# Two top-2 expert layers: from all experts for all tokens to sorted blocks of 128 slots

## The diff under test

Sublayers 2 and 11 sort their tokens as sublayer 5 does, with two choices for each token: 2,048 rows are scattered into 23 blocks of 128 slots, every block belongs to one expert. A block is loaded into a ring of four tiles, transposed, run through its expert (gate and up side by side in one bank, 352 columns), transposed again and multiplied by the down weights; VectorE weighs the result, GpSimd scatters it to DRAM. At the end both rows of every token are fetched, added to x and normalized. A ring tile comes free when its block has been weighed (`back.weighed`). In sublayer 2 the shared expert runs as 12 dense units of 512 tokens, six ahead of the blocks and six behind them.

```diff
-            2: lambda pg, n: weighted_experts(pg, n, 8, 2, True, 17), 5: top1_experts,
-            11: lambda pg, n: weighted_experts(pg, n, 8, 2, False, 11)}
+            2: lambda pg, n: top2_experts(pg, n, True), 5: top1_experts,
+            11: lambda pg, n: top2_experts(pg, n, False)}
...
     def scatter(self, pool):
...
-        for r in range(B * T):
-            pool.indirect_dma_start(self.dram, bass.IndirectOffsetOnAxis(ap=self.place_u[:, r:r + 1], axis=0),
-                                    self.rows[:, r, :], None).then_inc(self.scattered, 16)
+        for k in range(self.top):
+            for r in range(B * T):
+                pool.indirect_dma_start(self.dram, bass.IndirectOffsetOnAxis(ap=self.place_u[:, k, r:r + 1], axis=0),
+                                        self.rows[k][:, r, :], None).then_inc(self.scattered, 16)
 
     def load(self, sp, xs, summed):
 
-        sp.wait_ge(self.scattered, 16 * B * T)
+        sp.wait_ge(self.scattered, 16 * self.top * B * T)
         for j in range(self.blocks):
             if j >= RING:
                 sp.wait_ge(summed.sem, j + 1 - RING)
...
+class Returned:
...
+    def weigh(self, dve, j, y, row):
...
+        if j >= 3:
+            dve.wait_ge(self.returned[j % 3], 16 * (j // 3))
+        nc.vector.tensor_copy(self.ids[:, j:j + 1], row[:, D:D + 1])
+        nc.vector.tensor_scalar(self.y[:, j % 3, :], y, row[:, D + 1:D + 2], None, ALU.mult).then_inc(self.weighed.sem, 1)
...
+    def fetch(self, sp, out):
+
+        for k in range(3):
+            sp.wait_ge(self.returned[k], 16 * len(range(k, self.blocks, 3)))
+        for b in range(B):
+            sp.dma_start(out[:, b, :, :, :], self.dram[2 * b * S:2 * (b + 1) * S, :].rearrange("(t p k) d -> p t k d", p=P, k=2))\
+                .then_inc(self.back[b], 16)
+
+
+def top2_experts(pg, n, shared):
...
+    E, N, tiles = 8, 23, 6
...
+        first, second = (range(0, tiles + 2), range(tiles, 2 * tiles + 2)) if shared else ((), ())
+        with nc.Block() as block:
+            prefetch(pg, block, n, lambda sp: (slots.load(sp, xs, back.weighed), back.fetch(sp, ys)))
...
+                def turn_x(j):
+                    pe.wait_ge(slots.loaded[j], 16)
+                    pe.wait_ge(xT_taken.sem, j)
+                    for k in range(KD):
+                        last = nc.tensor.transpose(x_bank[:, k * P:(k + 1) * P], xs[:, j % RING, k * P:(k + 1) * P], pg.c("ident"))
+                    last.then_inc(xT_full.sem, 1)
+
+                def gate_up(j):
+                    expert = pe.value_load(slots.owner_i[0:1, j:j + 1], min_val=0, max_val=E - 1)
+                    pe.wait_ge(xT_taken.sem, j + 1)
+                    if j >= 2:
+                        pe.wait_ge(hidden_ready.sem, j - 1)
+                    for k in range(KD):
+                        last = nc.tensor.matmul(gu_bank(j)[:, 0:2 * HID], xsT[:, j % 2, k, :], wgu[:, expert, k, :],
+                                                start=(k == 0), stop=(k == KD - 1))
+                    last.then_inc(gu_full.sem, 1)
+                    return expert
...
+                for s in first:
+                    if s == 3:
+                        slots.tensor(pe, pg.bank[7])
+                    shared_step(s, tiles)
...
+                pe.wait_ge(slots.owners_ready.sem, 1)
+                turn_x(0)
+                experts = {}
+                for s in range(N + 2):
+                    if s + 1 < N:
+                        turn_x(s + 1)
+                    if s < N:
+                        experts[s] = gate_up(s)
+                    if 0 <= s - 1 < N:
+                        turn_hidden(s - 1)
+                    if s - 2 >= 0:
+                        down(s - 2, experts[s - 2])
+                for s in second:
+                    shared_step(s, 2 * tiles)
...
+            @block.vector
...
+                for s in range(N + 2):
+                    if s < N:
...
+                        nc.vector.scalar_tensor_tensor(out=half[:, s % 2, :], in0=tanh[:, s % 2, :], scalar=1.0,
+                                                       in1=gu_bank(s)[:, 0:HID], op0=ALU.add, op1=ALU.mult)\
+                            .then_inc(half_ready.sem, 1)
...
+                        nc.vector.scalar_tensor_tensor(out=hidden[:, s % 2, 0:HID], in0=half[:, s % 2, :], scalar=0.5,
+                                                       in1=gu_bank(s)[:, HID:2 * HID], op0=ALU.mult, op1=ALU.mult)\
+                            .then_inc(hidden_ready.sem, 1)
+                    if s >= 2:
+                        dve.wait_ge(down_done.sem, s - 1)
+                        back.weigh(dve, s - 2, y_bank(s - 2)[:, 0:D], xs[:, (s - 2) % RING, :])
...
+                def sums(b):
+                    dve.wait_ge(back.back[b], 16)
+                    before = total[:, b, :, :] if shared else pg.x[:, b, :, :]
+                    nc.vector.tensor_tensor(total[:, b, :, :], before, ys[:, b, :, 0, :], ALU.add).then_inc(summed.sem, 1)
+                    dve.wait_ge(summed.sem, 2 * b + 1)
+                    nc.vector.tensor_tensor(total[:, b, :, :], total[:, b, :, :], ys[:, b, :, 1, :], ALU.add).then_inc(summed.sem, 1)
...
+                for b in range(B):
+                    sums(b)
+                    if b >= 1:
+                        result(b - 1)
+                result(B - 1)
```

More of the change, by code:

```diff
@@ L227, in layouts @@
     cat = lambda a: np.concatenate(list(a), axis=-1)
[L228 to L232, removed]
+    pad = lambda a, rows: np.concatenate([a, np.zeros((rows - a.shape[0], a.shape[1]), np.float32)])
+    both = lambda g, u: cat(ptile(np.concatenate([g[e], u[e]], axis=1)) for e in range(8))
+    L[2] = [("gate", ptile(np.concatenate([w["L0_ffn_gate_w"].T, w["L0_ffn_shared_gate_w"]], axis=1))),
+            ("gu", both(w["L0_ffn_w_gate"], w["L0_ffn_w_up"])), ("d", cat(ptile(pad(a, 2 * P)) for a in w["L0_ffn_w_down"])),
+            ("sg", hidden_tiles(w["L0_ffn_sw_gate"], 6 * P)), ("su", hidden_tiles(w["L0_ffn_sw_up"], 6 * P)),
+            ("sd", ptile(pad(w["L0_ffn_sw_down"], 6 * P)))] + slot_tables(23, 2)
     L[3] = [("w", ptile(w["L1_attn_W_qkvu"].T)), ("wo", ptile(w["L1_attn_W_out"].T)),
@@ L254, in layouts, with slot_tables @@
         + [("qcos", qcos), ("qsin", qsin)]
[L255 to L259, removed]
+    turned = lambda a: a.transpose(0, 2, 1)
+    L[11] = [("gate", ptile(w["L3_ffn_Wg"].T)), ("gu", both(turned(w["L3_ffn_W1"]), turned(w["L3_ffn_W2"]))),
+             ("d", cat(ptile(pad(a, 2 * P)) for a in turned(w["L3_ffn_W3"])))] + slot_tables(23, 2)
+    L[5] += slot_tables(11, 1)
     return consts, L, overflow
-def slot_tables(blocks):
+def slot_tables(blocks, top):
     p, f = np.arange(P), np.float32
     rows = lambda v: np.tile(v.astype(f), (P, 1))
-    pads = B * S + p[:, None] + P * np.arange(blocks)
+    pads = top * B * S + p[:, None] + P * np.arange(blocks)
     return [("upper", np.triu(np.ones((P, P), f), 1)), ("ones", np.ones((P, P), f)),
             ("edges", rows(P * np.arange(8))), ("blocks", rows(np.arange(blocks))),
-            ("tokens", (p[:, None] + P * np.arange(B * T)).astype(f)),
+            ("tokens", (np.arange(top)[None, :, None] + top * (p[:, None, None] + P * np.arange(B * T))).astype(f)),
             ("pads", np.stack([pads, 0 * pads], -1).astype(f))]
@@ L1312, in _ @@
                         end.norm_pieces(dve, B - 1)[3]()
[L1315 to L1414, removed]
@@ new lines, in choose, with choose_two @@
+        nc.vector.reciprocal(slots.rows[0][:, :, D + 1], self.total[:]).then_inc(slots.rows_ready.sem, 1)
+    def choose_two(self, dve, slots):
+        nc, E, R = self.nc, self.E, B * T
+        chain = Chain(self.route_steps, dve, 0)
+        dve.wait_ge(self.logits_taken.sem, 1)
+        l = self.logits[:, :, 0:E]
+        mine, other = over(l, 3, E), over(l, 2, E)
+        nc.vector.tensor_tensor(self.beats[:], other, mine, ALU.is_gt)
+        chain.step(nc.vector.tensor_tensor(self.ties[:], other, mine, ALU.is_equal))
+        tri = shaped(self.pg.c("tri"), (8, 8))
+        chain.step(nc.vector.tensor_tensor(self.ties[:], self.ties[:], over(tri, 1, R), ALU.mult))
+        chain.step(nc.vector.tensor_tensor(self.beats[:], self.beats[:], self.ties[:], ALU.add))
+        chain.step(nc.vector.tensor_reduce(self.rank[:], self.beats[:], AX, ALU.add))
+        nc.vector.tensor_scalar(slots.chosen[:], self.rank[:], 2.0, None, ALU.is_lt).then_inc(slots.chosen_ready.sem, 1)
+        for k in range(2):
+            last = nc.vector.tensor_scalar(slots.choice[k][:], self.rank[:], float(k), None, ALU.is_equal)
+        chain.step(last)
+        chain.step(nc.vector.tensor_reduce(self.top1[:], l, AX, ALU.max))
+        if self.shared:
+            nc.vector.tensor_scalar(self.shifted[:, :, E:E + 1], self.logits[:, :, E:E + 1], -1.0, None, ALU.mult)
+        nc.vector.tensor_tensor(self.shifted[:, :, 0:E], l, over(self.top1[:], 2, E), ALU.subtract).then_inc(self.shifted_ready.sem, 1)
```

(241 more changed lines are left out.)

167 lines of the change are left out of this document (30 added, 137 removed).

## The computation

```python
def _L3_ffn_ref(x, Wg, W1, W2, W3):          # sublayer 11
    scores = jnp.einsum('btd,ed->bte', x, Wg)
    topk_s, topk_i = jax.lax.top_k(scores, TOP_K)
    probs = jax.nn.softmax(topk_s, axis=-1)
...
    w = jnp.einsum('btk,btke->bte', probs, onehot)
    for e in range(E):
        h = jax.nn.silu(jnp.einsum('btd,hd->bth', x, W1[e])) * jnp.einsum('btd,hd->bth', x, W2[e])
        y = y + w[..., e:e + 1] * jnp.einsum('bth,dh->btd', h, W3[e])
    return y
```

```python
    sh = jax.nn.silu(x @ sw_gate) * (x @ sw_up)
    shared_out = sh @ sw_down
    shared_gate = jax.nn.sigmoid(x @ shared_gate_w)
    return moe_out + shared_out * shared_gate
```

## Baseline

| what | value |
|---|---|
| time, median of 3 runs (range) | 2436.85 us (2426.34 to 2437.55) |
| time of the profiled execution / its span | 2424.95 us / 2423.2 us |
| mean granted TensorE clock | 0.855 of full |
| PE (TensorE) busy | 1980.2 us, 82% of the span |
| DVE (VectorE) busy | 1122.7 us, 46% |
| ACT (ScalarE) busy | 525.5 us, 22% |
| POOL (GpSimd) busy | 545.3 us, 23% |
| gate and up products of sublayers 2 and 11 (L1361) | first at 313.9 us, last at 2406.6 us |

### Profiler output for the unedited kernel

One profiled execution on the slowest core, in us unless ns is written; L12 is line 12 of the kernel. 1 busy time (PEld: TensorE's weight loads), 2 busy tenths in 40 slices (PEclk: granted clock), 3 DMA queues, 4 the chain that ended last, 5 costly groups with the idle time before them and its releaser, 6 DMA issues. The chain is left out here.

```text
span 2423.2 us, 27109 instructions
## 1 busy us (share of the span) xinstructions
PE 1980.2 (82%) x9422; PEld 1307.9 (54%) x9422; DVE 1122.7 (46%) x2435; ACT 525.5 (22%) x1246; POOL 545.3 (23%) x481
## 2 busy tenths in 40 slices
PE   3225789997997679799988779995889889987898
PEld 1113467775664546466676656553544656554675
DVE  5996522224325523266623347234665443444232
ACT  0001311112002212155503334102333010111111
POOL 4751212220001211211001111002333033332122
PEclk8666889998867779899969989996676799989899
DMA  2003000000005110300020000003000200000000
GB/s 72 14 12 136 27 1 0 0 0 14 0 0 211 51 35 23 156 18 1 1 83 0 0 12 1 1 0 148 1 0 0 84 1 1 0 0 0 1 0 17
DMA packets 27004, 68.02 MB, mean 28 GB/s; under 512 B 18000, under 2 KB 23648, under 8 KB 25120
## 3 DMA queue, kind: packets, MB, share of 16 engines
q1 hardware_dynamic: 25584, 62.87, 6.9%
q0 software_dynamic: 1328, 3.95, 0.5%
HBM read 60.77 MB, written 6.05 MB: 28 GB/s over the span
## 5 line engine op out<-in xcount | busy, mean ns | idle before, releaser
L1361 PE MATMUL bank<-s_xT,weights 128*128 x896 | 213.5, 385 | 0.0
L676 POOL TENSOR_TENSOR s_probs<-s_probs,s_sums 128x512 f32<-128x512 f32 (+1 forms) x128 | 119.5, 940 | 357.7 <-DVE s_sums L695 357.5
L1361 PEld LDWEIGHTS bank<-s_xT,weights 128*128 128x128 f32 x896 | 172.0, 193 | 26.7 <-issue 2.7
L1399 DVE SCALAR_TENSOR_TENSOR s_half<-s_tanh,bank 128x256 f32<-128x256 f32 x112 | 47.2, 421 | 252.5 <-ACT s_tanh L1387 249.5
L1413 POOL TENSOR_TENSOR s_scaled<-s_hidden,s_wsb 128x256 f32<-128x256 f32 x112 | 81.4, 727 | 276.2 <-ACT s_wsb L1394 276.2
L460 PE MATMUL bank<-weights,s_oT 128*128 128x256 f32 x416 | 112.0, 427 | 36.0 <-ACT s_oT L3478 15.7
L1378 PE MATMUL bank<-weights,s_scaled 128*128 128x256 f32 x448 | 126.6, 404 | 2.8 <-POOL s_scaled L1413 2.8
L3186 PE MATMUL bank<-s_xT,weights 128*96 128x256 f32 x512 | 126.8, 394 | 0.7 <-ACT s_xT L451 0.7
L963 ACT ACTIVATE weights<-bank 128x512 f32<-128x512 f32 (+1 forms) x192 | 97.4, 560 | 126.4 <-PE bank L911 83.0
L3136 POOL TENSOR_TENSOR s_rotated<-s_rotated,s_crossed 96x512 f32<-96x512 f32 x64 | 80.8, 1263 | 171.3 <-DVE s_crossed L3336 171.3
L460 PEld LDWEIGHTS bank<-weights,s_oT 128*128 128x128 f32 x416 | 86.1, 212 | 60.6 <-ACT s_oT L3478 17.9
(11 more groups left out here) (313 smaller groups left out, 3796.3 us busy)
## 6 DMA issues: line engine op xcount, KB each, us to landing
weights<-in_weights_dram SPq DMA_DIRECT2D x2, 8704.0 KB, 24.0
weights<-in_weights_dram SPq DMA_DIRECT2D x1, 8350.5 KB, 22.7
weights<-in_weights_dram SPq DMA_DIRECT2D x1, 7625.0 KB, 20.6
weights<-in_weights_dram SPq DMA_DIRECT2D x1, 4936.0 KB, 15.1
weights<-in_weights_dram SPq DMA_DIRECT2D x1, 4819.0 KB, 15.3
weights<-in_overflow_dram SPq DMA_DIRECT2D x1, 4096.0 KB, 32.7
weights<-in_weights_dram SPq DMA_DIRECT2D x1, 1600.0 KB, 8.8
weights<-in_weights_dram SPq DMA_DIRECT2D x1, 1545.0 KB, 8.7
```

The costliest lines, as they stand in the source:

```text
L676: self.nc.gpsimd.tensor_tensor(p, p, over(self.sums[:, m, :], 2, self.units[u]["keys"]), ALU.mult)\
L1361: last = self.nc.tensor.matmul(out, w[:, g, k, :], xT[:, k, :], start=(k == 0), stop=(k == KD - 1 and not more))
```

## Measured

New time over old: 1.0239, so slower.

The changed kernel takes 2488.02 us (median of 3 runs, 2486.87 to 2500.48), the kernel before 2436.85: a ratio of 1.0239, 95% interval 1.0174 to 1.0305. The change costs 51 us.

A forecast was written before the change was run, and what follows sets the result against it. TensorE was taken to bound both layers before, and serial rounds at 6.6 us after, TensorE under half busy. Layer 2 at +5 and layer 11 at +45 made +50 on 2437: 2487 us, range 2430 to 2540.

The forecast's parts named there:

- the ring of four: Layers 2 and 11: tile j+1 loads only once block j-3 is weighed, so each round is serial, 5.5 us at full clock.
- The round: One block's turn in layers 2 and 11: 5.5 us at full clock, 8.0 at half, taken as 6.6.
- weighing: Within each block's turn: two VectorE operations at 0.4 us, before the next tile can be loaded.
- the load: Within each block's turn: fetching the next tile into the ring after the weighing, 2.1 us.
- TensorE's own work: Each block's products and transposes: 1.2 us gate and up, 0.9 down, 0.4 four transposes; 2.6 us at full clock.
- Layer 2: First top-2 layer: 152 us of blocks plus 62 of dense units is 214 for 237; 28 given back, net +5 us.
- the 23 blocks: The sorted blocks replacing the steps in each of layers 2 and 11: 152 us a layer at 6.6 each.
- the overhead around them: Layer 2 outside blocks and dense units: draining, waiting for the sort and a longer ending give back 28 us.
- Layer 11: Last top-2 layer: blocks 152 us for 153, nothing hides the sort, plus fetching and the ending; net +45 us.
- the sort: Layer 11 before its blocks: 16 us of idleness for eight scatters, ten more for eight further ones.
- the ending: End of layer 11: fetching the rows, then summing and normalizing four batches; about 20 us with the fetching.
- The way to a faster kernel: Blocks at full clock, a round 5.5 us or 5 if loads land sooner: about 2420 us; chance of faster 0.13.

## Looking back

### Why the prediction was right

The forecast was 2487 us, slower by 50, because the ring of four would make the blocks serial; measured were 2488.02 and 51. The mechanism was right; the sum came out through sizes that were off in both directions.

- The main cause. A tile's load waits for the weighing of the block whose down product ends the step ahead, so TensorE stands idle some 2.65 us in each of 38 rounds (a round is the turn of one block), and with those pauses its granted clock is 0.67 on average. With eight tiles in the ring instead of four and nothing else changed, the idleness goes, the clock is 1.00, a round falls from 7.9 to 2.5 us, and the kernel takes 2314.2 us: 174 less than as changed, and 4.9% less than before. With five tiles it took 2325.02 in one run. Sorting the tokens was not the mistake; a ring one tile too short was.
- The round, forecast at 6.6 us, took 7.9. Two of its parts came out near: weighing, forecast at 0.8, took 0.55 (416.16 to 416.70), and the load 2.1, as forecast. The term that was mis-sized is TensorE's own work: put at 2.6 us at full clock with 1.1 added for a lower one, it took 5.3 (what is left of 7.9). With useless products in the pauses and the ring still at four the clock was 1.00, a round 6.1 us, and this work 3.4 us (363.28 to 366.67 in that trace), not 2.6. Part of the 0.8 us is the load of the expert's number into a register, which stands behind the wait for the tile: moving it ahead brought gate and up 0.4 to 0.6 us nearer and a round to 6.9 us. The lower clock then cost 1.9 us (3.4 to 5.3), not 1.1. The average was nearly as assumed (2.6 us stretched to 3.7 is a clock of 0.70, measured 0.67), but it was 0.57 in the work and 0.85 in the pauses, so an average over the round says too little of what the work pays.
- What a page says of this. The Trainium skill, TensorE: Matmul & The Clock Gate, section "HAM oscillation — how this bites in real kernels", tells of a loop that waits for a load after each tile and starts every tile at the lower clock. This case agrees that pauses bring the clock down: 0.67 to 0.68 with pauses of 2.65 us, 1.00 with the pauses filled down to 0.5 us. It agrees only in part on where a tile starts: some rounds open with transposes of 0.69 us, at a clock of 0.50 (410.66), others with 0.44 us, at 0.94 (418.77), and gate and up behind either took 2.71 us, at 0.50.
- Layer 2, forecast at +5 us, took +11.2 (260.4 to 271.6): the 23 blocks 165 us instead of the 152 forecast (18 steady rounds 143.0, the beginning and the end, where little is waited for, 22.3 together), the overhead around them grew by some 20 us instead of 28 (271.6 less 165.3 for the blocks, 350.57 to 515.88, and 62 for the dense units, twice the 31.1 of the second six, is 44.3; before, 260.4 less 236.3 for the steps, 313.86 to 550.15, is 24.1).
- Layer 11, forecast at +45, took +62.0: up to the first block +30.7 where 26 were forecast for the sort (16 scatters instead of none), blocks +11.2 where -1 was, the ending +20.0 where 20 were.
- What hid the misses: layer 3, which nobody touched and the forecast did not mention, ran 11.2 us shorter (192.3 to 181.1), and the before of the profile is at the low end of its runs (2424.95, median 2436.85). The two layers together came out 23 us over the forecast, and these two things took about as much off again: that the total fits to a microsecond is luck.
- The way to a faster kernel that was named, full clock through the blocks at 5 to 5.5 us a round and 2420 us, was not reached: with the clock held at full by useless products a round took 6.1 us and the kernel 2447.02, still 1.0059 of the kernel before (means of runs made side by side). The way that was found, a longer ring, the forecast did not name, though its mechanism points at it.

### What to carry to other kernels

When a loop is cut into shorter steps, count its buffers again in steps. The one-choice layer has a ring of four as well, but works a block of 11.4 us (884.48 to 895.91 in the trace of before) in two steps. There the load that takes the first tile again was issued 16 us before TensorE came to it:

```profile
891.08 0.32 SPq L1692 DMA_DIRECT2D s_xs<-s_slots  x1
907.34 0.38 PE L1842 MATMUL bank<-const,s_xs 128*128 128x128 f32 x2
```

With a block in one step the same ring left the load no time at all, and one tile more was worth 163 us. Ask of each buffer which instruction frees it, and where in the order of the engine that waits for it this instruction stands; if it is the last of the step ahead, transfer and work alternate. Here a pause on TensorE cost twice, its own 2.65 us and some 1.9 us through the clock of the work beside it. Work that can run ahead of a wait (a register load, here) belongs ahead of it.

### What the runs showed of the hardware that was not expected

Layer 3's program is the same in all six kernels, and it took from 181.1 to 206.1 us. Its windows, before and then after, in the usual columns:

```profile
655.00:675.00 20.00, 19.31 (x53) 11.19 (x54) 3.99 (x8) 0.60 (x1) 0.00 (x0) 0.50 0.00 0
675.00:695.00 20.00, 20.00 (x107) 14.83 (x106) 6.49 (x13) 4.15 (x10) 0.25 (x1) 0.99 0.00 0
695.00:715.00 20.00, 20.00 (x58) 11.38 (x57) 6.96 (x18) 0.00 (x0) 1.14 (x2) 0.53 0.00 0
```

```profile
646.00:666.00 20.00, 20.00 (x111) 14.50 (x111) 10.63 (x25) 1.98 (x6) 1.39 (x2) 1.00 0.00 0
666.00:686.00 20.00, 19.31 (x92) 12.52 (x90) 4.65 (x9) 2.77 (x5) 0.00 (x0) 0.91 0.00 0
706.00:726.00 20.00, 20.00 (x55) 11.41 (x54) 4.21 (x9) 0.00 (x0) 0.00 (x0) 0.50 0.00 0
```

TensorE is busy for 19.3 to 20 of 20 us in all of them, and yet the granted clock is 0.50 in some (1.2 GHz), with half the instructions done: this is not the low clock of an idle engine. In the kernel before the first window at 0.50 is 655 to 675, 100 us into layer 3; after the change it is 706 to 726, 140 us into it. Layer 3 was shortest (181.1) where TensorE had run the blocks of layer 2 with pauses at 0.67, and 206.1 where it had run them at 1.00, with the ring of eight as with the filled ring of four. That would mean that time given back in layer 2 is partly taken again in layer 3, but it is not shown: the ring of five also ran its blocks at 1.00 and had 195.3 us in layer 3, the register load moved early had 0.76 in layer 2 and 203.7 us in layer 3, there is one trace for each kernel, the kernel before by itself varies by 12 us between runs, and no run varied the history of TensorE alone.

The traces do show what TensorE did there. The stretch of 655 to 675 ends so:

```profile
671.66 1.06 PE L2631 MATMUL bank<-s_weighted,s_vpad 128*32 128x256 f32 x2
672.51 0.64 PE L2633 MATMUL bank<-s_weighted,s_vpad 128*32 128x128 f32 x2
673.07 3.22 PE L478 MATMUL bank<-s_xT,weights 128*128 128x256 f32 x8
676.22 0.92 PE L2621 MATMUL bank<-s_q2T,s_kblk 32*128 32x256 f32 x4
```

Of its 53 instructions 44 have the forms 32*128 and 128*32, and in the stretch of 706 to 726 after the change all 55; in the one above the clock rose while eight of the form 128*128 ran, from 0.50 (668 to 672) to 1.00 (676 to 680). But with the register load moved early TensorE was also granted 1.00 with 84 of 97 instructions of the narrow forms (566 to 586). What sets these stretches stays open. The Trainium skill, TensorE: Matmul & The Clock Gate, Part 1, states full clock for a TensorE kept busy; here the measurement decides, 0.50 with TensorE at work in 19.31 of 20 us.
